# Context values of a cross-attention kernel: one float32r pass over high and low weights, halves summed by VectorE, in place of a two-pass float32 product copied by ScalarE

## The chip, the cores and the metric

One core of one Trainium2 chip runs the whole program. The time is the device time of one execution in microseconds (us). Three runs of the kernel before gave 727.52, 727.86 and 729.48 us; their median is 727.86 us.

## The reference, cut to what matters

B = 4 batches, T = 256 positions, C = 128 channels, 16 heads of 8, a context of S = 1601 rows of 64 channels per batch. Two layers, each attention and then a feed-forward block of eight experts; layer 0 has causal self attention and cross attention, layer 1 cross attention alone.

```python
qc = _heads(x @ Wcq + bcq)
kc = _heads(cross_input @ Wck + bck)
vc = _heads(cross_input @ Wcv + bcv)            # 1601 x 64 times 64 x 128: the values that the change is about
attc = jnp.einsum('bhqd,bhkd->bhqk', qc, kc) * scale
y = y + jnp.einsum('bhqk,bhkd->bhqd', jax.nn.softmax(attc, axis=-1), vc)
...
x = x + jnp.tanh(g_xattn[0]) * _L0_xattn_ref(_layernorm(x), ctx_512, ...)
x = x + jnp.tanh(g_ffn[0]) * _L0_ffn_ref(_layernorm(x), ...)     # softmax gate, top 2 of 8 in groups, silu
x = x + jnp.tanh(g_xattn[1]) * _L1_xattn_ref(_layernorm(x), ctx_512, ctx_512, ...)
x = x + jnp.tanh(g_ffn[1]) * _L1_ffn_ref(_layernorm(x), ...)     # sigmoid gate, top 2, gelu, a shared expert
```

## The kernel before, in words

**Phases and cycles.** The work is cut into eight phases F, each one layer of one batch; two batches are in flight (lanes), so the layers of the phases run 0, 0, 1, 1, 0, 0, 1, 1. Within a phase the attention runs in cycles, 224 in all: a cycle k is one tile of 128 keys (13 per batch, the last of 65) for one of two groups of heads. TensorE makes the scores of cycle k with eight float32r products (`score_cycle`, L1272), ScalarE takes their exponentials in two pieces (L749: a wide one of 1536 columns and a narrow one of 512), and TensorE multiplies the exponentials of the cycle before by the values (`value_cycle`, eight products in two passes each, L1303). `score_cycle(k)` begins with a wait for the wide exponential of cycle k-1 (L1267). When a group of heads is complete, VectorE turns the accumulator and divides (`output`, L986 to L1003; the turn is L992, and it releases `acc_read`); the first `value_cycle` of the next group waits for `acc_read` (L1297).

**Side steps.** All other work of a phase (the feed-forward of the phase before, and keys, values and queries for the phase after) is cut into steps, in lists written by hand (`FIRST`, `FIRST_REST`, `SECOND`, `MIDDLE`, `RESTART`, `FINISH`, L155 to L189). `side_slots` (L204) spreads a list evenly over the slots of a phase, two to a cycle: after the scores and after the values. A step whose kind stands in `UNPLACED` (L192) takes no place of its own; it shares the slot of the step that follows. Phases 0 and 4 hold the list of the second batch of a layer, or of a restart; F = 1, 2, 5 and 6 run MIDDLE, F = 3 and F = 4 RESTART, F = 0 SECOND. Each engine takes its parts of the steps strictly in this order; no engine skips an instruction that waits.

**Two spare banks.** Nearly every side step of TensorE writes one of two PSUM banks, `spare0` and `spare1`, in turn (`SPARE_PLACE`, L223 to L229). `spare_take` (L426) makes TensorE wait until the result of the step two before, in the same bank, was read; the reader, VectorE or ScalarE, releases it with `spare_free` (L442).

**The values step.** `VALUES` are the context values of the next phase. Before, there are four steps per phase of up to four key tiles each: TensorE multiplies float32 context by float32 weights (`cv_w`, L1441 to L1444, two passes per tile), and ScalarE copies 512 columns from the spare bank into `v_cross` (tile `vo`, L791 to L801).

**Neighbours on VectorE.** `key_split` has four parts over the 1601 keys of the next phase: the maximum (L904), the minimum with its bounds (L906 and L889 to L898), the rounding to high parts (L914), the low parts (L916); after the last SyncE places the keys by DMA. The layer norm is a chain of small operations (L860 to L876) in three steps. `route1` (L1063 to L1026) chooses the experts of layer 1.

**A rarely taken body.** `exact_max` (L1308) on TensorE reads a flag and jumps (L1314) over a body of some 260 to 400 instructions, nine times in the program.

```python
for n, (kt, rows) in enumerate(value_tiles(i)):
    mm = pe.matmul(ps[0:rows, n * C:n * C + C], cxT[lane][:, kt * P:kt * P + rows].bitcast(F32),
                   cv_w[layer_of(F + 1)][:], start=True, stop=True, skip_group_check=True)
```

## Time and profile before

| | before |
|---|---|
| runs, us | 727.52, 727.86, 729.48 |
| profiled execution, us | 728.57 |
| its span on the chip, us | 726.6 |
| TensorE busy | 602.6 us, 83% of the span, 6711 instructions |
| VectorE busy | 352.2 us, 48%, 1071 instructions |
| ScalarE busy | 504.0 us, 69%, 610 instructions |
| GpSimd busy | 11.6 us, 2% |
| DMA | 38.11 MB, mean 52 GB/s |
| instructions in TensorE's program | 16,401 |

The span is what lies between the first and the last record of the trace; 2 us of the profiled execution lie outside it. A TensorE row shows pipelined products, so its "busy" holds overlap. Times in the trace are microseconds from the start of the span. An idle time in square brackets stands before the row, with the work that ended it; "issue" means that the trace shows no work that was waited for. The granted clock is 1.00 at 2.4 GHz and 0.50 at 1.2 GHz.

### The profile page before, as it was taken

The numbers are of one execution on the slowest core, as the hardware profiler recorded it, in microseconds if no ns is written. First come the engines' busy times: TensorE is split into PE (matmuls) and PEld (weight loads), VectorE is DVE, ScalarE is ACT, GpSimd is POOL, SyncE is SP. The second block draws the span as 40 slices with busy tenths as digits, with TensorE's granted clock in tenths as the row PEclk, the third lists the DMA queues.
The fourth block names the chain that finished last, engine by engine and source line by source line (L and its number), as shares of the span: only waits on it lengthen the run. The fifth ranks groups of instructions, "written<-read, shape, count | busy, mean of one in ns | idle before, by whom it ended". The sixth has DMA issues, their size and how long they took to land. (4 is left out here: it accounts for less than half of the span.)

```text
span 726.6 us, 16235 instructions
## 1 busy us (share of the span) xinstructions
PE 602.6 (83%) x6711; PEld 333.8 (46%) x6711; DVE 352.2 (48%) x1071; ACT 504.0 (69%) x610; POOL 11.6 (2%) x32
## 2 busy tenths in 40 slices
PE   2758896899989998798887978899978999778755
PEld 1434452456535554344443445456634565334334
DVE  6542360565515754447534574267532675213355
ACT  2429885766798558798576884876678756898821
POOL 3000000000000000000000000000000000000000
PEclk9979997999999999899889997999999999999975
DMA  5365131003020030120401012000300011100000
GB/s 179 82 216 150 52 112 60 2 1 131 8 63 1 2 137 33 24 81 2 143 15 53 30 48 95 9 1 2 136 33 2 1 75 63 34 2 1 2 7 7
DMA packets 30173, 38.11 MB, mean 52 GB/s; under 512 B 10408, under 2 KB 26374, under 8 KB 30086
## 3 DMA queue, kind: packets, MB, share of 16 engines
q1 hardware_dynamic: 29510, 35.30, 14.7%
q0 software_dynamic: 576, 1.57, 0.6%
q8 instruction: 63, 1.03, 0.6%
q14 instruction: 24, 0.20, 0.1%
HBM read 6.77 MB, written 0.52 MB: 10 GB/s over the span
## 5 line engine op out<-in xcount | busy, mean ns | idle before, releaser
L749 ACT ACTIVATE probs<-score_ps 128x1536 f32<-128x1536 f32 (+1 forms) x448 | 432.4, 1012 | 135.2 <-PE score_ps L1272 112.1
L1303 PE MATMUL acc<-probs,vo 128*9 128x256 f32 (+1 forms) x3328 | 231.1, 394 | 20.4 <-ACT probs L749 10.3
L1272 PE MATMUL score_ps<-qo,ko 32*128 32x256 f32 (+1 forms) x1664 | 109.6, 338 | 41.8 <-ACT probs L749 32.3
L1303 PEld LDWEIGHTS acc<-probs,vo 128*9 128x9 f32 (+1 forms) x3328 | 72.9, 91 | 113.9 <-issue 39.3
L1272 PEld LDWEIGHTS score_ps<-qo,ko 32*128 32x128 f32 (+1 forms) x1664 | 64.8, 189 | 113.2 <-ACT probs L749 76.8
L1473 PE MATMUL spare<-xT,w13T 128*128 128x256 f32 x256 | 71.8, 404 | 5.3 <-DVE y L1074 3.3
L992 DVE STREAM_TRANSPOSE turned<-acc 128x512 f32<-128x512 f32 x24 | 17.2, 716 | 97.6 <-PE acc L1303 93.2
L1473 PEld LDWEIGHTS spare<-xT,w13T 128*128 128x128 f32 x256 | 43.5, 189 | 27.4 <-issue 9.0
L1076 DVE SCALAR_TENSOR_TENSOR y<-spare,combine,y 128x128 f32<-128x128 f32 x112 | 34.0, 346 | 22.2 <-PE spare L1499 14.6
L1478 PE MATMUL spare<-w2T,hidT 128*128 128x128 f32 x256 | 36.4, 285 | 2.0 <-DVE hidT L1204 1.8
L814 ACT ACTIVATE q_sign<-spare 128x512 f32<-128x512 f32 x32 | 19.0, 595 | 26.2 <-PE spare L1473 26.2
L1478 PEld LDWEIGHTS spare<-w2T,hidT 128*128 128x128 f32 x256 | 31.5, 191 | 10.1 <-issue 4.3
L1198 DVE SCALAR_TENSOR_TENSOR hidT<-q_sign,spare 128x512 f32<-128x512 f32 x32 | 22.0, 686 | 26.3 <-ACT q_sign L814 25.1
L1443 PE MATMUL spare<-w_cv,cxT 128*128 128x128 f32 (+1 forms) x208 | 33.2, 302 | 0.4 <-ACT vo L799 0.4
L1204 DVE SCALAR_TENSOR_TENSOR hidT<-hidT,spare 128x512 f32<-128x512 f32 x32 | 22.0, 687 | 23.1 <-PE spare L1473 22.2
L1443 PEld LDWEIGHTS spare<-w_cv,cxT 128*128 128x128 f32 (+1 forms) x208 | 27.1, 202 | 11.3 <-issue 9.6
L789 ACT ACTIVATE kf<-spare,qk_b 128x512 f32<-128x512 f32 (+1 forms) x32 | 18.7, 602 | 9.7 <-PE spare L1439 9.6
L1499 PE MATMUL spare<-wf,hidT 64*128 64x128 f32 x128 | 22.3, 341 | 1.1 <-issue 0.7
L1439 PE MATMUL spare<-cxT,w_ck 128*128 128x512 f32 (+1 forms) x64 | 20.6, 422 | 2.3 <-issue 1.7
L799 ACT ACTIVATE vo<-spare 128x512 f32<-128x512 f32 (+1 forms) x32 | 16.5, 515 | 8.5 <-PE spare L1443 7.5
L1499 PEld LDWEIGHTS spare<-wf,hidT 64*128 64x128 f32 x128 | 19.1, 239 | 4.1 <-issue 3.3
L1146 DVE TENSOR_TENSOR cxT<-spare,cxT 64x512 fp32r<-64x512 f32 (+2 forms) x20 | 9.8, 489 | 20.2 <-ACT cxT L779 19.5
(183 smaller groups left out, 509.2 us busy)
## 6 DMA issues: line engine op xcount, KB each, us to landing
ko<-kp_cross SPq DMA_DIRECT2D x26, 800.5 KB, 5.5
raw<-in_L_ffn_w_weight SPq DMA_DIRECT2D x12, 256.0 KB, 3.0
qo<-qp_cross SPq DMA_DIRECT2D x24, 128.0 KB, 2.1
cx<-in_ctx SPq DMA_DIRECT2D x4, 384.0 KB
qo_self<-qp_self SPq DMA_DIRECT2D x12, 128.0 KB, 2.3
ko_self<-kp_self POOLq DMA_DIRECT2D x12, 128.0 KB, 2.6
qo<-zeros SPq DMA_DIRECT2D x8, 128.0 KB, 2.2
xs<-in_x SPq DMA_DIRECT2D x4, 128.0 KB, 3.1
```

The source lines that it names most:

```text
L749: act.activation(dst, src, ACT.Exp, scale=SCALE).then_inc(probs_ready, 1)
L814: act.activation(gate_tanh, ps[:], ACT.Tanh, scale=0.5).then_inc(tanh_ready, 1)
L1076: ins = dve.scalar_tensor_tensor(ffn[lane][:, t, :], src, combine[:, t, e:e + 1], ffn[lane][:, t, :], ALU.mult, ALU.add)
L1198: spare_free(dve.scalar_tensor_tensor(hidT[:, i % 2, :, :].rearrange("p c t -> p (c t)"), gate_tanh, 1.0, ps[:], ALU.add, ALU.mult), use)
L1204: spare_free(dve.scalar_tensor_tensor(hid, hid, 0.5, ps[:], ALU.mult, ALU.mult), use)
L1272: mm = pe.matmul(score_ps[0:keys, at:at + nq], k_op[rows, PAIR * g + n, kt * P:kt * P + keys], q_op[rows, PAIR * g + n, q0:T], start=(n == ...
L1303: mm = pe.matmul(acc[32 * i:32 * i + D + 1, T * n + q0:T * n + T], v_op[0:keys, kt, h, :], probs[0:keys, k % PROBS, at:at + nq], start=(kt ...
L1439: mm = pe.matmul(ps[:, 0:c1 - c0], ck_w[layer_of(F + 1)][:, n, :], cxT[lane][:, c0:c1], start=(n == 0), stop=(n == 1))
L1443: mm = pe.matmul(ps[0:rows, n * C:n * C + C], cxT[lane][:, kt * P:kt * P + rows].bitcast(F32), cv_w[layer_of(F + 1)][:], start=True, stop= ...
L1473: mm = pe.matmul(ps[:, n * T:n * T + T], w13T[:, 4 * i + 2 * (kind == "up") + n, :], xT[:], start=True, stop=True, skip_group_check=True)
L1478: mm = pe.matmul(ps[:, t * C:t * C + C], hidT[:, i % 2, n, t * P:t * P + P], w2T[:, 2 * i + n, :], start=(n == 0), stop=(n == 1), skip_gro ...
L1499: mm = pe.matmul(ps[:, n * T + t * C:n * T + t * C + C], gelu[rows, c, t * P:t * P + P], wf2[rows, c, :], start=True, stop=True, skip_grou ...
```

## The change

The weights of the values (`cv_w`) become two float32r halves side by side, high and low parts, 128 by 2 by 128. One float32r pass of 256 columns per key tile takes the place of a float32 product of 128 columns in two passes. A PSUM bank of 512 columns now holds two key tiles, not four, so there are seven values steps per phase instead of four, each with one VectorE `tensor_reduce` that adds the high and low products while it reads PSUM and writes `v_cross`. ScalarE's copies go. `placed` takes values steps 0, 2 and 4 out of the count of places, so that four of the seven are counted, and the three share the slot of the step behind them. The lists keep their text: in MIDDLE, `VALUES[0:1]`, `[1:2]`, `[2:3]` and `[3:]` now stand for steps 0, 1, 2 and 3 to 6 of seven.

At the start of the program the raw value weights go to buffers of their own; ScalarE makes the high part and VectorE the low part of layer 0's, VectorE both of layer 1's, and the waits on `weights_ready`, `perm_ready` and `late_ready` each count one more. The tile of zeros shrinks from 256 to 64 columns and is broadcast when the queries are placed. TensorE's program has 16,196 instructions after the change. Lines of the changed kernel are 18 to 20 higher than those of the kernel before where TensorE's code stands, and 2 higher in VectorE's helpers.

```diff
-    return [(kt, P if kt < KT - 1 else LAST) for kt in range(4 * bank, min(4 * bank + 4, KT))]
+    return [(kt, P if kt < KT - 1 else LAST) for kt in range(2 * bank, min(2 * bank + 2, KT))]
...
-VB = -(-KT // 4)
+VB = -(-KT // 2)
...
+def placed(step):
+
+    kind, i = step
+    return kind not in UNPLACED and not (kind == "values" and i % 2 == 0 and i < VB - 1)
...
-    places = sum(kind not in UNPLACED for kind, _ in steps)
+    places = sum(placed(step) for step in steps)
...
-        at += step[0] not in UNPLACED
+        at += placed(step)
...
-        cv_w = [sb(f"w_cv{l}", [2 * CC, C]) for l in range(2)]
+        cv_w = [sb(f"w_cv{l}", [2 * CC, 2, C], F32R) for l in range(2)]
...
-                sp.wait_ge(weights_ready, 4)
-                sp.wait_ge(perm_ready, 2)
+                sp.wait_ge(weights_ready, 5)
+                sp.wait_ge(perm_ready, 3)
...
+                    act.activation(cv_w[0][:, 0, :], qk_raw["cv"], ACT.Copy).then_inc(weights_ready, 1)
...
-                elif kind == "values":
-                    if i == 0:
-                        wait_positive(act, probs_used, FIRST_UNIT[max(F, 0)] // 2)
-                        if F == 0:
-                            spare_read(act, (F, "turn", TURNS - 1))
-                    tiles = value_tiles(i)
-                    k0, n, rows = tiles[0][0], len(tiles), tiles[0][1]
-                    ps = spare_wait(act, use)
-                    spare_free(act.activation(v_cross[lane][0:rows, k0:k0 + n, :, 0:D],
-                                              ps[0:rows, 0:n * C].rearrange("p (t h d) -> p t h d", t=n, h=H),
-                                              ACT.Copy), use)
...
+                    dve.wait_ge(weights_ready, 5)
+                    dve.tensor_tensor(cv_w[0][:, 1, :], qk_raw["cv"], cv_w[0][:, 0, :].bitcast(F32), ALU.subtract)\
+                       .then_inc(perm_ready, 1)
...
+                    link(dve.tensor_copy(cv_w[1][:, 0, :], qk_raw["v1"]))
+                    dve.tensor_tensor(cv_w[1][:, 1, :], qk_raw["v1"], cv_w[1][:, 0, :].bitcast(F32), ALU.subtract)\
+                       .then_inc(late_ready, 1)
...
+                elif kind == "values":
+                    if i == 0:
+                        wait_positive(dve, probs_used, FIRST_UNIT[max(F, 0)] // 2)
+                        if F == 0:
+                            spare_read(dve, (F, "turn", TURNS - 1))
+                    tiles = value_tiles(i)
+                    k0, n, rows = tiles[0][0], len(tiles), tiles[0][1]
+                    ps = spare_wait(dve, use)
+                    parts = ps[0:rows, 0:2 * n * C].rearrange("p (t two h d) -> p t h d two", two=2, h=H, d=D)
+                    spare_free(dve.tensor_reduce(v_cross[lane][0:rows, k0:k0 + n, :, 0:D], parts, AX.X, ALU.add), use)
...
-                    pe.wait_ge(loaded_cross, 16 * CROSS_LOADS)
+                    pe.wait_ge(weights_ready, 5)
+                    pe.wait_ge(perm_ready, 3)
...
-                        mm = pe.matmul(ps[0:rows, n * C:n * C + C], cxT[lane][:, kt * P:kt * P + rows].bitcast(F32),
-                                       cv_w[layer_of(F + 1)][:], start=True, stop=True, skip_group_check=True)
+                        mm = pe.matmul(ps[0:rows, 2 * n * C:2 * n * C + 2 * C], cxT[lane][:, kt * P:kt * P + rows],
+                                       cv_w[layer_of(F + 1)][:].rearrange("i n c -> i (n c)"), start=True, stop=True,
+                                       skip_group_check=True)
```

The order of VectorE in phase 0, cycles 19 to 22, behind the signs of the queries (`k_range` the extremes of the keys, `vo` the values, `kp_cross` the split keys). Before:

```order
L934 TENSOR_SCALAR q_sign<-qf_cross 128x256
L935 TENSOR_SCALAR q_sign<-qf_cross 128x256
L904 TENSOR_REDUCE k_range<-kf 128x1
L906 TENSOR_REDUCE k_range<-kf 128x1
L892 TENSOR_TENSOR k_range<-k_range 128x1
L893 TENSOR_SCALAR bounds<-head_of,k_range 128x16
L894 TENSOR_SCALAR bounds<-head_of,k_range 128x16
L895 TENSOR_SCALAR bounds<-head_of,k_range 128x16
L896 TENSOR_SCALAR bounds<-head_of,k_range 128x16
L914 CAST kp_cross<-kf 128x1601
L916 TENSOR_TENSOR kp_cross<-kf,kp_cross 128x1601
```

and with the change:

```order
L1186 TENSOR_REDUCE vo<-spare 128x32x8
L906 TENSOR_REDUCE k_range<-kf 128x1
L1186 TENSOR_REDUCE vo<-spare 128x32x8 x3
L908 TENSOR_REDUCE k_range<-kf 128x1
L894 TENSOR_TENSOR k_range<-k_range 128x1
L895 TENSOR_SCALAR bounds<-head_of,k_range 128x16
L896 TENSOR_SCALAR bounds<-head_of,k_range 128x16
L897 TENSOR_SCALAR bounds<-head_of,k_range 128x16
L898 TENSOR_SCALAR bounds<-head_of,k_range 128x16
L1186 TENSOR_REDUCE vo<-spare 128x32x8 x2
L916 CAST kp_cross<-kf 128x1601
L1186 TENSOR_REDUCE vo<-spare 65x16x8
```

Seven reductions into `vo` now stand among the four parts of the key split: one ahead of the maximum, three between maximum and minimum, two behind the bounds and one behind the rounding, and the low parts (L918) follow.

The order of VectorE at the head of phase 4, cycles 129 to 131, from the end of the expert choice (`combine`) to the bounds, with the output of a group of heads (`turned`, `recip`, `part_y`, `y`) in it. Before:

```order
L1026 TENSOR_TENSOR combine<-e_rank,red_r 128x2x8
L992 STREAM_TRANSPOSE turned<-acc 128x512
L994 RECIPROCAL recip<-turned 128x16
L998 TENSOR_TENSOR part_y<-turned,recip 128x128
L1002 TENSOR_TENSOR y<-y,part_y 128x2x8x8
L904 TENSOR_REDUCE k_range<-kf 128x1
L906 TENSOR_REDUCE k_range<-kf 128x1
L892 TENSOR_TENSOR k_range<-k_range 128x1
L893 TENSOR_SCALAR bounds<-head_of,k_range 128x16
L894 TENSOR_SCALAR bounds<-head_of,k_range 128x16
```

and with the change:

```order
L1028 TENSOR_TENSOR combine<-e_rank,red_r 128x2x8
L1186 TENSOR_REDUCE vo<-spare 128x32x8
L906 TENSOR_REDUCE k_range<-kf 128x1
L1186 TENSOR_REDUCE vo<-spare 128x32x8
L994 STREAM_TRANSPOSE turned<-acc 128x512
L996 RECIPROCAL recip<-turned 128x16
L1000 TENSOR_TENSOR part_y<-turned,recip 128x128
L1004 TENSOR_TENSOR y<-y,part_y 128x2x8x8
L1186 TENSOR_REDUCE vo<-spare 128x32x8
L908 TENSOR_REDUCE k_range<-kf 128x1
L894 TENSOR_TENSOR k_range<-k_range 128x1
```

Two reductions and the maximum over 1601 keys now stand ahead of the turn of the accumulator, and a third reduction stands behind the output.

The order of VectorE in phase 1, in the layer norm ahead of the next queries (`rs_t` and `rstd` are its inverse square root, `xn` the normed input, `xT` its transpose); Before:

```order
L871 TENSOR_TENSOR rs_t<-rstd 128x2
L872 SCALAR_TENSOR_TENSOR rs_t<-rs_t,var 128x2
L873 SCALAR_TENSOR_TENSOR rstd<-rs_t,rstd 128x2
L871 TENSOR_TENSOR rs_t<-rstd 128x2
L872 SCALAR_TENSOR_TENSOR rs_t<-rs_t,var 128x2
L873 SCALAR_TENSOR_TENSOR rstd<-rs_t,rstd 128x2
L871 TENSOR_TENSOR rs_t<-rstd 128x2
L872 SCALAR_TENSOR_TENSOR rs_t<-rs_t,var 128x2
L873 SCALAR_TENSOR_TENSOR rstd<-rs_t,rstd 128x2
L876 TENSOR_SCALAR xn<-xs,mv,rstd 128x128 x2
```

and with the change:

```order
L1186 TENSOR_REDUCE vo<-spare 128x32x8
L873 TENSOR_TENSOR rs_t<-rstd 128x2
L874 SCALAR_TENSOR_TENSOR rs_t<-rs_t,var 128x2
L875 SCALAR_TENSOR_TENSOR rstd<-rs_t,rstd 128x2
L873 TENSOR_TENSOR rs_t<-rstd 128x2
L874 SCALAR_TENSOR_TENSOR rs_t<-rs_t,var 128x2
L875 SCALAR_TENSOR_TENSOR rstd<-rs_t,rstd 128x2
L1186 TENSOR_REDUCE vo<-spare 128x32x8
L873 TENSOR_TENSOR rs_t<-rstd 128x2
L874 SCALAR_TENSOR_TENSOR rs_t<-rs_t,var 128x2
L875 SCALAR_TENSOR_TENSOR rstd<-rs_t,rstd 128x2
L878 TENSOR_SCALAR xn<-xs,mv,rstd 128x128 x2
```

Two of the seven reductions now stand within the layer norm, ahead of the first and the third of its rounds (L873 to L875).

## Rows read from the trace of the kernel before

**Rows 1.** The page of the profile: engines' busy time, the instruction queue, a DMA.

```profile
PE 602.6 (83%) x6711; PEld 333.8 (46%) x6711; DVE 352.2 (48%) x1071; ACT 504.0 (69%) x610; POOL 11.6 (2%) x32
...
q8 instruction: 63, 1.03, 0.6%
...
qo<-zeros SPq DMA_DIRECT2D x8, 128.0 KB, 2.2
```

**Rows 2.** Groups by line: engine, operation, out<-in, count | busy us, mean ns | idle before.

```profile
L799 ACT ACTIVATE vo<-spare 128x512 f32<-128x512 f32 (+1 forms) x32 | 16.5, 515 | 8.5 <-PE spare L1443 7.5
...
L904 DVE TENSOR_REDUCE k_range<-kf 128x1 f32<-128x1601 f32 x8 | 14.5, 1816 | 0.5 <-DVE q_sign L935 0.4
...
L914 DVE CAST kp_cross<-kf 128x1601 fp32r<-128x1601 f32 x7 | 6.9, 992 | 0.4
...
L942 DVE TENSOR_REDUCE span<-spare 16x1 f32<-16x256 f32 x12 | 5.0, 417 | 0.4
```

**Rows 3.** Stretches F=0, 3, 4, a bare one: length; busy by engine; clock; DMA; GB/s.

```profile
93.44:104.69 11.25, 10.51 (x127) 6.08 (x128) 8.74 (x14) 9.34 (x13) 0.00 (x0) 1.00 0.14 48
333.91:347.41 13.50, 11.07 (x131) 6.48 (x132) 11.60 (x26) 13.31 (x17) 0.00 (x0) 1.00 0.01 1
418.78:431.86 13.08, 9.57 (x98) 5.89 (x98) 10.78 (x27) 11.43 (x15) 0.00 (x0) 0.87 0.01 1
641.05:651.33 10.28, 7.71 (x121) 3.28 (x122) 0.00 (x0) 9.69 (x10) 0.00 (x0) 1.00 0.01 2
```

**Rows 4.** Timeline of TensorE in phase 0: start, length, engine, line, count, idle.

```profile
95.30 1.16 PE L1443 MATMUL spare<-w_cv,cxT 128*128 128x128 f32 x8
...
100.42 0.43 PE L1443 MATMUL spare<-w_cv,cxT 128*65 128x128 f32 x2
...
102.09 0.51 PE L1272 MATMUL score_ps<-qo,ko 32*128 32x256 f32 x8 [0.25 <-ACT probs L749]
...
104.14 0.51 PE L1272 MATMUL score_ps<-qo,ko 32*128 32x256 f32 x8 [0.36 <-ACT probs L749]
```

**Rows 5.** Timeline of VectorE in phase 0, the key split.

```profile
96.21 1.82 DVE L904 TENSOR_REDUCE k_range<-kf 128x1 f32<-128x1601 f32 x1 [0.21 <-DVE q_sign L935]
...
100.53 0.23 DVE L896 TENSOR_SCALAR bounds<-head_of,k_range 128x16 f32<-128x16 f32 x1
```

**Rows 6.** Timeline of VectorE in phase 3, where the expert choice ends.

```profile
339.21 1.82 DVE L904 TENSOR_REDUCE k_range<-kf 128x1 f32<-128x1601 f32 x1
```

**Rows 7.** Timeline of ScalarE in phase 3, the wide exponential of cycle 102.

```profile
343.26 1.49 ACT L749 ACTIVATE probs<-score_ps 128x1536 f32<-128x1536 f32 x1
```

**Rows 8.** Timeline of VectorE in phase 4: the turn and the maximum behind it.

```profile
423.53 0.72 DVE L992 STREAM_TRANSPOSE turned<-acc 128x512 f32<-128x512 f32 x1
...
425.10 1.81 DVE L904 TENSOR_REDUCE k_range<-kf 128x1 f32<-128x1601 f32 x1
```

**Rows 9.** Timeline of VectorE in phase 2: the last expert, the layer norm's end.

```profile
271.22 0.61 DVE L1076 SCALAR_TENSOR_TENSOR y<-spare,combine,y 128x128 f32<-128x128 f32 x2 [1.25 <-PE spare L1478]
...
275.63 0.60 DVE L876 TENSOR_SCALAR xn<-xs,mv,rstd 128x128 f32<-128x128 f32 x2
```

**Rows 10.** Timeline of TensorE in phase 2: the transpose of the normed input.

```profile
276.56 0.44 PE L1356 MATMUL spare<-ident,xn 128*128 128x128 f32 x2
```

**Rows 11.** The jump over the rarely taken body, all nine.

```profile
L1314 PEldq COMPARE_BRANCH  x9: 317/405/3291, 28.2 to 624.4; - x9
```

**Rows 12.** Timeline of TensorE behind the jump of phase 0.

```profile
113.78 0.80 PE L1272 MATMUL score_ps<-qo,ko 32*128 32x256 f32 x8 [3.63 <-issue]
...
116.89 1.46 PE L1303 MATMUL acc<-probs,vo 128*9 128x256 f32 x11 [1.36 <-issue]
```

**Rows 13.** Timeline of TensorE behind the jump of phase 5.

```profile
544.61 0.84 PE L1303 MATMUL acc<-probs,vo 128*9 128x256 f32 x9 [2.79 <-issue]
```

**Rows 14.** Stretches at the lower clock, in phase 4 and phase 3.

```profile
425.78:429.19 3.41, 3.41 (x24) 2.12 (x16) 3.31 (x5) 1.95 (x3) 0.00 (x0) 0.50 0.00 0
357.51:367.75 10.24, 9.06 (x68) 5.13 (x68) 3.52 (x10) 3.88 (x4) 0.00 (x0) 0.50 0.12 35
```

More of the change, by code:

```diff
@@ L332, in flamingo @@
         q_parts = [sb("qp_self", [P, 2, T], F32R), sb("qp_cross", [P, 2, T], F32R)]
-        zeros = sb("zeros", [P, T])
+        zeros = sb("zeros", [P, ZEROS])
         k_range = sb("k_range", [P, 2, 3])
@@ L566, in _ @@
                 load(qk_raw["ck"][CC * half:CC * half + CC, :], Wck, loaded_cross)
-                load(cv_w[0][CC * half:CC * half + CC, :], Wcv, loaded_cross)
+                load(qk_raw["cv"][CC * half:CC * half + CC, :], Wcv, loaded_cross)
             load(v_w[:], Wv, loaded_cross)
@@ L632, in place_queries @@
                 for c, part in enumerate(Q_PART):
-                    src = zeros[:] if part == ZERO else q_parts[a][:, part, :].bitcast(F32)
-                    sp.dma_start(part_rows(operands(F, a)[1], c), src)\
-                      .then_inc(q_placed[a], 16)
+                    dst = part_rows(operands(F, a)[1], c)
+                    if part == ZERO:
+                        src = zeros[:].unsqueeze(1).to_broadcast([P, T // ZEROS, ZEROS])
+                        dst = dst.rearrange("p j (n w) -> p j n w", w=ZEROS)
+                    else:
+                        src = q_parts[a][:, part, :].bitcast(F32)
+                    sp.dma_start(dst, src).then_inc(q_placed[a], 16)
             def place_shift(F, a):
```

11 lines of the change are left out of this document (6 added, 5 removed).

## The prediction

> **What bounds the kernel now.** I read the page first [rows 1]: TensorE is busy 602.6 us of 726.6, ScalarE 504.0, VectorE 352.2. By shares VectorE has room, and the change moves work to it from the two fuller engines. A share is a mean over stages, so the next view is the stretches in which the values are made [rows 3]. In a stretch with nothing but attention, five cycles take 10.28 us, **2.05 us a cycle**, with ScalarE busy 9.69 of it and VectorE idle. In the stretches with the values VectorE is anything but idle: 8.74 us of 11.25 in phase 0, 11.60 of 13.50 in phase 3, 10.78 of 13.08 in phase 4. There the key split runs on it, and the values step lies beside the key split in all three. So the question is not how much VectorE has to do but where the new reductions stand in its queue, and who waits for them. TensorE does: it has two spare banks, and values step n+2 cannot start before step n has been read out. The order lists and the timelines [rows 4 to 10] answer that.
>
> **Prices.** The groups by line [rows 2] give them. A VectorE reduction of 256 PSUM columns takes 417 ns (L942) and one of 1601 columns 1816 ns (L904): (1816 - 417) / (1601 - 256) = 1.04 ns a column, so a reduction of 512 columns takes 417 + 256 x 1.04 = **0.68 us**, the last one of 256 columns 0.42. Per phase that is 6 x 0.68 + 0.42 = 4.5 us, for eight phases 36 us added to VectorE. Below that no row goes; pairs 128 columns apart are shown by no row, so the upper bound is two clocks a column, 0.15 + 512 x 2.08 / 1000 = 1.2 us. I take 0.68, as L942 reads PSUM and is nearest.
> Here the cast of the keys, 992 ns for the same 1601 columns (L914), shows that a reduction runs at half the pace of a copy. The Trainium skill, VectorE: DVE Perf Modes, section Rules for kernel authors, says of a reduction on a hot path that it is the slowest operation of VectorE and that one should restructure. That speaks against this change, and the two rows agree with it; it gives no other sum than the 0.68 us.
> TensorE: eight passes of L1443 take 1.16 us [rows 4], 0.145 us a pass. Of 26 passes a phase 13 go, 13 x 0.145 = 1.9 us, if a pass of twice the columns takes no longer; nothing goes if it takes twice as long. I take 1.6 us a phase, near the former, as eight scores products of 256 columns take 0.51 [rows 4]. ScalarE loses its 32 copies, 16.5 us, 2.1 us a phase [rows 2].
>
> **Phase 0** (cycles 19 to 22), down VectorE's new order. The signs end at 96.00, 0.21 us before the maximum [rows 5]. Then values 0 to 96.7, the maximum (1.82) to 98.5, values 1 to 99.2, 2 to 99.9, 3 to 100.6; minimum and bounds took from 96.21 + 1.82 = 98.03 to 100.53 + 0.23 = 100.76, so 2.8 with the gap behind them, to 103.4; values 4 to 104.1. TensorE cannot start step 6 before that: 104.2, where it started its last values at 100.42 [rows 4]. From that step to the scores of cycle 22 lay 102.09 - 100.42 - 0.25 = 1.42 us of work, less 0.1 for the shorter step, then 0.5 for the scores: the wide exponential of cycle 22 at 106.0, that of cycle 23 one cycle later, 108.1. The stretch ended with its beginning at 104.69 [rows 3]. **+3.4 us.** The waits of 0.25 and 0.36 for exponentials [rows 4] are used up in this. Before, it was ScalarE that freed the bank, and it had nothing long in its queue.
>
> **Phase 3** (cycles 100 to 103). The maximum begins at 339.21 [rows 6], so VectorE is free then: values 0 to 339.9, maximum 341.7, values 1 to 342.4, 2 to 343.1, minimum and bounds to 345.9, values 3 to 346.6. TensorE's step 5 waits for that, and the scores of cycle 102 stand behind it: 346.6 + 0.2 for the step + 0.5 for the scores = 347.3 for the wide exponential that came at 343.26 [rows 7]. **+4.0 us.**
>
> **Phase 4** (cycles 129 to 132). VectorE is free at 423.53 [rows 8], and now values 0, the maximum and values 1 stand ahead of the turn of the accumulator, for which the next group's values wait. Values 0 to 424.2, maximum 426.0, values 1 to 426.7; the output takes 425.10 - 423.53 = 1.57, to 428.3; values 2 to 429.0, minimum and bounds 431.8, values 3 to 432.5. Step 5 waits for it; scores behind it, wide exponential of cycle 131 at 433.2, of cycle 132 at 435.3, against 431.86, the end of the stretch. **+3.4 us.**
>
> **Phases 1, 2, 5, 6.** The last expert's sum ends at 271.22 + 0.61 and the norm at 275.63 + 0.60 [rows 9], a chain of 4.4 us. Values 1 and 2 now stand in it: 1.4 us more. TensorE came to the transpose of the normed input at 276.56 without a wait [rows 10], 0.3 us after it was ready. Now it is ready at 277.6, 1.05 later. Against that stand 1.6 us saved on TensorE in each of the four phases, and the 1.25 us for which VectorE and TensorE wait for each other ahead of the last expert [rows 9], which an earlier values step fills. From -1.5 to +1.05 each, -6 to +4.2 in all; I take **+1**, as the chain on VectorE has no slack here.
> In the prologue the extra subtraction and seven reductions are covered by a wait of TensorE for its code, and the later ones by key placing: 0, between -1 and +1.5. The two small copies in the setup step lie where VectorE is free: 0. The zeros now go out in rows of a quarter of the length; their DMA landed after 2.2 us [rows 1], is the fourth part of the queries, and the shift is placed behind it, so 0; if it landed twice as late and were waited for, +2.2 at a phase's start.
>
> **The clock.** After TensorE stood still (3.63 us [rows 12], 2.79 [rows 13]) stretches at a granted 0.50 follow, 3.41 and 10.24 us long [rows 14]. Phases 0 and 3 ran at 1.00 [rows 3] and now hold waits of about 3 us each. A bare cycle's 7.71 / 5 = 1.54 us of TensorE becomes 3.1, 1 us more than a cycle; for 3.41 us that is 1.2 each. **+2**, between 0 and +6.
>
> **Code.** TensorE's program gets 205 instructions shorter, so the places at which it is cut into pieces move. The instruction queue moved 63 packets and 1.03 MB [rows 1], 16.3 KB a packet; at 64 bytes an instruction in the compiled program that is 256 instructions. The nine jumps of TensorE took 317 to 3291 ns, with 405 in the middle [rows 11]: dear ones are those whose target lay in a packet that was not there. Behind a jump, dear or cheap, a second wait follows where the target stood close to a packet's end: 1.36 us [rows 12], 2.79 [rows 13]. Counting the jumps in both compiled programs, the target in phase 0 moves away from such an end (-2.5 with the lower clock behind it), so do those in phase 3 (-2.5) and 5 (-3); that of phase 4 no longer skips a packet (-1.5), and that of phase 1 comes to lie four instructions ahead of an end (+3). **-6.5**, between 0 and -10.
> The Trainium skill, Runtime: NRT & Kernel Launch, section Instruction fetch mechanics, says that crossing such a block is mostly hidden and that a taken jump out of the window at hand forces a fetch. By the first half the sum has no code term; rows 13 speak against it, rows 11 for the second half.
>
> **Sum.** 3.4 + 4.0 + 3.4 + 1 + 2 - 6.5 = +7.3. Against the profiled execution of 728.57 that is 735.9; the median of the runs lies 0.7 lower, so **735**. A measurement of this kernel can tell 0.3%, 2.2 us, from no change: 725.7 to 730.0 counts as the same.
>
> **Rivals.**
> *Savings come off (faster), chance 0.17.* VectorE takes the reductions in its gaps, TensorE and ScalarE lose 1.6 and 2.1 us a phase, and the stretches shrink towards their cycles: -2 in phase 0, -1.2 in phase 3, -2 in phase 4, -1.5 in each of four others, -11 in all, 717. For it: ScalarE is busy 13.31 of 13.50 in phase 3 [rows 3]. Against: the orders put 1.8 and 2.8 us of key split between reductions that TensorE waits for. It decides for this case if TensorE's steps 3, 5 and 6 find their bank free.
> *They cancel, 0.12.* The code term at its bound, -10, and the four middle phases at -1.5 instead of +1 in sum: about 728.
> *No code term, 0.14.* The pieces stay hidden or move elsewhere: 735 + 6.5 = 741.5.
> *A dear reduction, 0.07.* At 1.2 us each the chains in phases 0, 3 and 4 and in the four middle phases grow by 0.5 for each reduction in them, five, four, four and four times two: 21 x 0.5 = 10.5, 745.5.
> My forecast has the other 0.50.
>
> **Range and chances.** From 719 (over half of the first rival out, 0.11) to 745 (the last one half out, with a tail, 0.06): 0.83 inside. Faster by over 0.3%: the first rival and 0.02 of the second, 0.19. Within 0.3%: the rest of the second and 0.03 of the forecast's lower end, 0.13. Slower: 0.68.
>
> **What would show it.** The reduction at 0.68 us; TensorE idle before its values steps in phases 0 and 3, released by VectorE, some 3 us each; the wide exponentials of cycles 23, 102 and 132 later by 3 to 4 us against the cycles ahead of them; a jump in phase 1 followed by a wait of 2 to 3 us, none in phase 5. I am wrong if TensorE finds its banks free in phases 0, 3 and 4, or if the stretches at the lower clock end up shorter by more than these waits add.

## The result, and the profile after

The changed kernel takes **762.0 us** in the median (760.81 to 766.02), the kernel before 728.0 beside it: a ratio of 1.047, interval 1.044 to 1.050, 34 us slower. The forecast was 735 with a range up to 745; the sign was right, the size was not. The profiled execution has a span of 760.1 us.

The groups by line of the changed kernel (engine, operation, out<-in, count | busy us, mean ns of one | idle before, released by):

```profile
L1462 PE MATMUL spare<-w_cv,cxT 128*128 128x256 f32 (+1 forms) x104 | 29.6, 380 | 18.0 <-DVE vo L1186 17.8
L1186 DVE TENSOR_REDUCE vo<-spare 128x256 f32<-128x512 f32 (+1 forms) x56 | 35.3, 650 | 7.0 <-PE spare L1462 4.7 <-DVE q_sign L937 0.2
L1374 PE MATMUL spare<-ident,xn 128*128 128x128 f32 x32 | 8.5, 356 | 24.9 <-DVE xn L878 23.2 <-DVE cxT L1154 1.7
```

VectorE's 56 reductions are 35.3 us, as priced (36). Two rows are new in kind. TensorE stood still for 17.8 us ahead of the values products until a reduction was done; that is the wait the prediction walked through. And it stood still for 23.2 us ahead of the transposes of the normed input until the norm was done (8.8 us in the kernel before). The 14.4 us more all stand in phases 1, 2, 5 and 6. That is the wait it nearly left out.

The same stretches in both kernels, each from the beginning of one wide exponential to that of another, so that the cycles in them are the same. Of the changed kernel, phases 0, 3 and 4 (they answer to [rows 3]), then the feed-forward norm and the first expert of phases 1 and 2, then the attention norm of phase 2 (columns: length; busy of TensorE, its weight loads, VectorE, ScalarE, GpSimd; granted clock; DMA share; GB/s):

```profile
93.15:108.61 15.46, 10.89 (x114) 5.10 (x114) 12.74 (x21) 7.75 (x9) 0.00 (x0) 0.89 0.12 36
353.94:373.04 19.10, 13.33 (x118) 6.51 (x119) 15.51 (x33) 11.84 (x13) 0.00 (x0) 0.73 0.07 26
445.23:463.24 18.01, 11.00 (x89) 5.51 (x93) 15.48 (x34) 9.96 (x12) 0.00 (x0) 0.62 0.00 1
141.09:157.75 16.66, 14.63 (x125) 8.09 (x126) 8.64 (x36) 8.95 (x13) 0.00 (x0) 0.80 0.00 1
...
235.82:249.85 14.03, 12.22 (x96) 7.19 (x97) 6.72 (x31) 7.22 (x11) 0.00 (x0) 0.76 0.00 1
283.39:301.48 18.09, 15.24 (x148) 8.47 (x149) 10.87 (x35) 9.69 (x10) 0.00 (x0) 0.81 0.10 31
```

The last three of these stretches in the kernel before:

```profile
138.57:152.10 13.53, 12.73 (x124) 7.41 (x125) 6.01 (x27) 9.33 (x13) 0.00 (x0) 0.87 0.01 2
223.82:232.72 8.90, 8.56 (x96) 5.25 (x96) 3.92 (x19) 7.21 (x10) 0.00 (x0) 1.00 0.01 2
266.16:281.13 14.97, 13.88 (x163) 8.34 (x163) 8.40 (x31) 10.78 (x14) 0.00 (x0) 1.00 0.00 1
```

Phases 0, 3 and 4 became 4.2, 5.6 and 4.9 us longer, the two feed-forward stretches 3.1 and 5.1, the attention stretch 3.1. VectorE is busier by its reductions; ScalarE's share fell; and the granted clock fell in every one of them. Cut so from end to end, in a table worked out from the beginnings of all 224 wide exponentials of both traces, the 33.6 us by which the last of them is later against the first are made up as follows:

| stretch | predicted, us | measured, us |
|---|---|---|
| values beside the key split, phases 0, 3, 4 | +3.4, +4.0, +3.4, lower clock +2 | +4.2, +5.6, +4.9 |
| phases 1, 2, 5, 6, feed-forward norm to the first expert | in the +1 | +3.1, +5.1, +1.6, +4.9 = **+14.7** |
| phases 1, 2, 5, 6, attention norm and queries | in the +1 | +2.2, +3.1, +1.9, +3.2 = **+10.5** |
| jumps and what follows them (the late stretches), phases 0 to 6 | -2.5, +3, 0, -2.5, -1.5, -3, 0 | -1.4, +4.3, -0.5, +0.1, -5.7, -4.0, -0.1 = -7.3 |
| all else | 0 | +1.0 |

Stretches are read from one traced execution of each kernel; those of e4, e7, e9 and e12 below (737.20, 766.61, 737.87 and 740.56 us) are the slowest of their kernel's runs, the last two of a slower group, and that of e2 (746.61 us) is one of its two faster runs, so totals go by the medians.

**The walk of phase 0 holds.** TensorE's values steps there in the changed kernel (start, length, engine, line, count, idle before), where rows in between are the scores and values of the cycles:

```profile
96.65 0.50 PE L1462 MATMUL spare<-w_cv,cxT 128*128 128x256 f32 x2 [0.47 <-DVE vo L1186]
99.11 0.50 PE L1462 MATMUL spare<-w_cv,cxT 128*128 128x256 f32 x2 [1.95 <-DVE vo L1186]
...
103.83 0.33 PE L1462 MATMUL spare<-w_cv,cxT 128*65 128x256 f32 x1 [2.14 <-DVE vo L1186]
```

The last step, predicted for 104.2, starts at 103.83 in a trace that is 0.3 us ahead at the start of this stretch. The scores behind it then take 0.80 instead of 0.51, at the lower clock, and with that the 3.4 of the walk become 4.2. In phases 3 and 4 the places hold too. The step that the walk follows there starts at 366.46 and 458.77:

```profile
366.46 0.79 PE L1462 MATMUL spare<-w_cv,cxT 128*128 128x256 f32 x2 [0.69 <-DVE vo L1186]
...
458.77 0.79 PE L1462 MATMUL spare<-w_cv,cxT 128*128 128x256 f32 x2 [1.53 <-DVE vo L1186]
```

Counted from the moment at which VectorE is free for the key split, at 359.22 and 449.97 here and at 339.21 and 423.53 in the kernel before, that is 346.45 and 432.33 in the times of the kernel before; the walk had 346.6 and 432.5.

**The miss.** TensorE in phase 2 of the changed kernel, around the feed-forward norm:

```profile
237.03 0.50 PE L1462 MATMUL spare<-w_cv,cxT 128*128 128x256 f32 x2
237.46 0.51 PE L1290 MATMUL score_ps<-qo,ko 32*128 32x256 f32 x8
239.78 0.44 PE L1374 MATMUL spare<-ident,xn 128*128 128x128 f32 x2 [1.80 <-DVE xn L878]
240.15 1.05 PE L1321 MATMUL acc<-probs,vo 128*9 128x256 f32 x16
241.13 1.02 PE L1381 MATMUL spare<-router_w,xT 128*128 128x8 f32 x4
242.08 0.80 PE L1290 MATMUL score_ps<-qo,ko 32*128 32x256 f32 x8
242.81 2.07 PE L1493 MATMUL spare<-xT,w13T 128*128 128x256 f32 x4
244.81 1.90 PE L1321 MATMUL acc<-probs,vo 128*9 128x256 f32 x16
```

and VectorE there:

```profile
237.74 0.16 DVE L875 SCALAR_TENSOR_TENSOR rstd<-rs_t,rstd 128x2 f32<-128x2 f32 x1
237.94 0.69 DVE L1186 TENSOR_REDUCE vo<-spare 128x256 f32<-128x512 f32 x1
238.54 0.15 DVE L873 TENSOR_TENSOR rs_t<-rstd 128x2 f32<-128x2 f32 x1
```

Three things come together. Values step 0 takes no place of its own, so the transposes stand ahead of the values of a cycle (240.15), not behind them as before: one slot earlier. The step itself is 0.50 us long where four tiles took 1.16 [rows 4]. And the norm is 0.6 us longer by the reduction in it. TensorE waits 1.80 us; behind the wait the same products take 0.80, 2.07 and 1.90 us that take 0.51, 1.13 and 1.05 at the full clock. The lower clock did not follow every such wait. Ahead of the eight norms of these phases TensorE waits 1.42 to 2.40 us; in five of the eight stretches the lower clock follows, and three stay at 1.00 (both norms of phase 5 and the attention norm of phase 1). In the feed-forward norms of phases 5 and 6 the wait is 1.54 us in both; the first stretch stays at 1.00 and loses 1.6 us, the second has 0.75 and loses 4.9.

### The profile page after: what moved, and what is told of

Its sections match the earlier page's. It is cut to its first block and busy times, and to the rows that moved or that the text cites. A ratio compares the mean times of both kernels' runs of the same rounds, so it can differ in the third digit from the quotient of the medians.

```text
span 760.1 us, 16073 instructions
## 1 busy us (share of the span) xinstructions
PE 614.0 (81%) x6607; PEld 331.0 (44%) x6607; DVE 385.7 (51%) x1130; ACT 491.4 (65%) x579; POOL 11.4 (2%) x32
## 5 line engine op out<-in xcount | busy, mean ns | idle before, releaser
L1321 PE MATMUL acc<-probs,vo 128*9 128x256 f32 (+1 forms) x3328 | 236.6, 405 | 15.3 <-ACT probs L761 7.1
L1290 PE MATMUL score_ps<-qo,ko 32*128 32x256 f32 (+1 forms) x1664 | 112.0, 345 | 38.0 <-ACT probs L761 29.4
L1290 PEld LDWEIGHTS score_ps<-qo,ko 32*128 32x128 f32 (+1 forms) x1664 | 66.6, 194 | 112.1 <-ACT probs L761 75.8
L1493 PE MATMUL spare<-xT,w13T 128*128 128x256 f32 x256 | 75.4, 422 | 5.3 <-DVE hidT L1216 2.8
L1493 PEld LDWEIGHTS spare<-xT,w13T 128*128 128x128 f32 x256 | 46.3, 200 | 27.4 <-issue 10.8
L1462 PE MATMUL spare<-w_cv,cxT 128*128 128x256 f32 (+1 forms) x104 | 29.6, 380 | 18.0 <-DVE vo L1186 17.8
L1186 DVE TENSOR_REDUCE vo<-spare 128x256 f32<-128x512 f32 (+1 forms) x56 | 35.3, 650 | 7.0 <-PE spare L1462 4.7
L1462 PEld LDWEIGHTS spare<-w_cv,cxT 128*128 128x128 f32 (+1 forms) x104 | 18.6, 224 | 32.9 <-DVE vo L1186 20.6
L1374 PE MATMUL spare<-ident,xn 128*128 128x128 f32 x32 | 8.5, 356 | 24.9 <-DVE xn L878 23.2
```

Source lines behind the costliest of these rows:

```text
L1186: spare_free(dve.tensor_reduce(v_cross[lane][0:rows, k0:k0 + n, :, 0:D], parts, AX.X, ALU.add), use)
L1290: mm = pe.matmul(score_ps[0:keys, at:at + nq], k_op[rows, PAIR * g + n, kt * P:kt * P + keys], q_op[rows, PAIR * g + n, q0:T], start=(n == ...
L1321: mm = pe.matmul(acc[32 * i:32 * i + D + 1, T * n + q0:T * n + T], v_op[0:keys, kt, h, :], probs[0:keys, k % PROBS, at:at + nq], start=(kt ...
L1462: mm = pe.matmul(ps[0:rows, 2 * n * C:2 * n * C + 2 * C], cxT[lane][:, kt * P:kt * P + rows], cv_w[layer_of(F + 1)][:].rearrange("i n c -> ...
L1493: mm = pe.matmul(ps[:, n * T:n * T + T], w13T[:, 4 * i + 2 * (kind == "up") + n, :], xT[:], start=True, stop=True, skip_group_check=True)
```

## The experiments

Each is measured against the kernel before, run beside it; the stretches are those of the table above. Sums over the four feed-forward and the four attention stretches of phases 1, 2, 5 and 6, against the kernel before, worked out in the same way:

| kernel | feed-forward norms, us | attention norms, us |
|---|---|---|
| changed kernel | +14.7 | +10.5 |
| e1, no reductions | +2.1 | -0.1 |
| e2, slots as before, two steps in each | +0.4 | +7.9 |
| e3, TensorE kept busy | +5.5 | +8.6 |
| e4, values behind the queries | -3.6 | -1.7 |
| e11, before with moved slots | +3.5 | -1.5 |
| e12, before with longer norms | 0.0 | +2.9 |
| e13, before with both | +5.7 | +3.0 |

**e1: ScalarE copies the high products, no reductions.**

```diff
-                    parts = ps[0:rows, 0:2 * n * C].rearrange("p (t two h d) -> p t h d two", two=2, h=H, d=D)
-                    spare_free(dve.tensor_reduce(v_cross[lane][0:rows, k0:k0 + n, :, 0:D], parts, AX.X, ALU.add), use)
...
+                    parts = ps[0:rows, 0:2 * n * C].rearrange("p (t two h d) -> p two t h d", two=2, h=H, d=D)
+                    spare_free(act.activation(v_cross[lane][0:rows, k0:k0 + n, :, 0:D], parts[:, 0], ACT.Copy), use)
```

> The changed kernel, but ScalarE copies the high products of each values step out of PSUM and VectorE has no reductions; the addition of the low products is left out. Same products on TensorE, same steps in the same slots, seven copies a phase. Theory Q (the loss is VectorE's queue: reductions stand ahead of norms and key splits that TensorE waits for): the stretches of phases 0, 3 and 4 and the norms of phases 1, 2, 5 and 6 come back to those of before within 1 us each, and the total is 720 to 733 us. Rival S (the loss in the four middle phases comes from steps that moved one slot ahead, which puts the transposes of the normed input before a values product that used to cover the norm): phases 0, 3 and 4 come back (-15), the middle phases do not, 742 to 752 us.

Measured: 724.15 us (721.53 to 727.34), ratio 0.994, interval 0.9915 to 0.9966. Phase 0 stands at -1.0 against before, phases 3 and 4 at +1.6 and +1.3 (ScalarE is the fuller engine there), the eight norms at +2.0 together. So 38 us went with the reductions, though passes and slots stayed. Theory Q holds as to what is needed for the loss; that slots alone would do it (rival S) falls. The kernel is no proof that the change is worth something without its sums: its jumps alone give -7.8 us against before, more than the whole gain.

**e2: the slots of the kernel before.**

```diff
-          + LN_FFN[1:2] + VALUES[0:1] + LN_FFN[2:] + [("xT_ffn", 0), ("router0", 0)] + experts0() + LN_ATTN[0:1] + VALUES[1:2]
-          + LN_ATTN[1:2] + VALUES[2:3] + LN_ATTN[2:] + [("xT_attn", 0), ("q_cross", 0)] + VALUES[3:] + WAIT
+          + LN_FFN[1:2] + VALUES[0:2] + LN_FFN[2:] + [("xT_ffn", 0), ("router0", 0)] + experts0() + LN_ATTN[0:1] + VALUES[2:4]
+          + LN_ATTN[1:2] + VALUES[4:6] + LN_ATTN[2:] + [("xT_attn", 0), ("q_cross", 0)] + VALUES[6:] + WAIT
```

> The changed kernel, with the middle list regrouped so that values steps 0+1, 2+3, 4+5 and 6 stand where four steps stood before; every other step of phases 1, 2, 5 and 6 is back in the slot it had in the kernel before. Rival S: the middle phases lose most of their 26 us, 738 to 748. Theory Q: the norms now have two reductions in them instead of one (0.7 us more each in two norms of four phases), but TensorE has more to do while it waits: 755 to 768.

Measured: 751.0 us (746.16 to 756.86), ratio 1.034, interval 1.026 to 1.041: between the two. The feed-forward norms are back (+0.4 for +14.7) although they hold two reductions now. So the reductions alone do not make the loss there; the slots are back, and with two steps in one slot more products stand ahead of the wait (four tiles, not two), and this run does not separate the two. The attention norms are not back (+7.9 for +10.5) with the old slots, and without reductions they are (e1, -0.1): there, the reductions make most of the loss. Its stretch of the feed-forward norm in phase 2 has the full clock:

```profile
231.28:240.87 9.59, 8.47 (x92) 4.87 (x92) 5.41 (x24) 6.73 (x10) 0.00 (x0) 1.00 0.01 2
```

**e3: TensorE kept busy ahead of the norms.**

```diff
+            def keep_busy(ps, n):
+                for _ in range(n):
+                    pe.matmul(ps[:, 0:CHUNK], ck_w[0][:, 0, :], cxT[0][:, 0:CHUNK], start=True, stop=True,
+                              skip_group_check=True)
...
                 elif kind == "xT_attn":
+                    if F in (1, 2, 5, 6):
+                        keep_busy(spare_take(pe, use), 9)
                     pe.wait_ge(xn_attn, F + 2)
                 elif kind == "xT_ffn":
+                    if F in (1, 2, 5, 6):
+                        keep_busy(spare_take(pe, use), 7)
                     pe.wait_ge(xn_ffn, F)
```

> The changed kernel, with TensorE kept busy by seven and nine extra products of 512 columns ahead of each wait for a normed input in phases 1, 2, 5 and 6 (their result is overwritten). They take no longer than the waits of 1.5 to 2.4 us. Theory C (about half of the loss in these phases is the lower clock that follows the wait): no stretch at 0.50 behind the norms, and 8 to 14 us less in these phases, 747 to 755 in all if the jumps cost as before. If the clock follows something else or costs nothing: 760 to 766.

Measured: 752.02 us (750.02 to 753.18), ratio 1.032, interval 1.029 to 1.035. More work on TensorE, and 10 us less than the changed kernel. The stretch of phase 2:

```profile
234.42:245.33 10.91, 10.91 (x103) 6.64 (x104) 6.49 (x30) 7.11 (x11) 0.00 (x0) 1.00 0.01 2
```

14.03 us at a granted 0.76 became 10.91 at 1.00. All eight stretches now stand at 1.00. Over the eight norms 25.2 became 14.1: **11.1 us of the loss are the lower clock behind the wait**, 9.2 of it in the feed-forward norms. Where the changed kernel had the lower clock, the five stretches gained 1.3 to 3.1 us each, 12.1 together; where it had kept the full clock, the three lost 0.1 to 0.7. So it is the clock, and not the filling as such, that gives the time back.

**e4: values behind the queries in phases 1, 2, 5 and 6.**

```diff
-          + LN_FFN[1:2] + VALUES[0:1] + LN_FFN[2:] + [("xT_ffn", 0), ("router0", 0)] + experts0() + LN_ATTN[0:1] + VALUES[1:2]
-          + LN_ATTN[1:2] + VALUES[2:3] + LN_ATTN[2:] + [("xT_attn", 0), ("q_cross", 0)] + VALUES[3:] + WAIT
-          + shift_steps(CROSS, 3 * WAIT))
+          + LN_FFN[1:2] + WAIT + LN_FFN[2:] + [("xT_ffn", 0), ("router0", 0)] + experts0() + LN_ATTN[0:1] + WAIT
+          + LN_ATTN[1:2] + WAIT + LN_ATTN[2:] + [("xT_attn", 0), ("q_cross", 0)] + WAIT + VALUES[0:2]
+          + [("bound", CROSS)] + VALUES[2:4] + [("count", 0)] + VALUES[4:] + [("shift", 0)])
```

> The changed kernel, with all seven values steps of phases 1, 2, 5 and 6 behind the queries, between bound, count and shift, where VectorE has little to do; plain waits stand where the values stood. Theory Q: the norms are as before and the 26 us of the middle phases go, apart from up to 1 us a phase for 2.9 us of products in cycles that ScalarE bounds: 734 to 742. If the loss were in TensorE's or PSUM's share of the pass itself it would move along with the steps: 755 to 765.

Measured: 733.98 us (732.5 to 737.2), ratio 1.007, interval 1.004 to 1.010. The norms are 5.3 us better than before, for about 5 us more, in the traced execution, in the late cycles and at the jumps behind them. The reductions and the passes are all there; only their neighbours changed.

**e5: late in phases 0, 3 and 4 as well** (on top of e4).

```diff
-          + blend(VALUES + 3 * WAIT, KEY_SPLIT) + shift_steps(CROSS, 3 * WAIT))
+          + blend(6 * WAIT, KEY_SPLIT) + [("bound", CROSS)] + VALUES[0:2] + [("count", 0)] + VALUES[2:6] + [("shift", 0)]
+          + VALUES[6:])
...
-           + HIDDEN1 + blend(VALUES + WAIT, KEY_SPLIT) + [("gateT", 0)] + shift_steps(CROSS, EXPERTS1))
+           + HIDDEN1 + blend(5 * WAIT, KEY_SPLIT) + [("gateT", 0)] + shift_steps(CROSS, EXPERTS1) + VALUES)
...
-    room = n - first - (TAIL if F < PHASES - 1 else 0)
+    room = n - first - (TAIL - 4 * (side_steps(F) is RESTART) if F < PHASES - 1 else 0)
```

> The kernel of e4, and in phases 0, 3 and 4 too the values steps stand behind the key split (phase 0: between bound, count and shift, the last behind the shift; phases 3 and 4: behind the shared expert, the lists ending three slots before the phase instead of seven). Theory Q: the +4.2, +5.6 and +4.9 us of the stretches in phases 0, 3 and 4 go, 717 to 724 in all. If something other than VectorE's order held TensorE there, a part stays: above 728.

Measured: 729.91 us (728.11 to 731.28), ratio 1.002, interval 1.0001 to 1.0039. The three stretches, taken two, one and two cycles longer, stand at +1.9, -0.2 and -6.4. The +1.9 holds 4.1 us of the two cycles in which most of the values steps of phase 0 now lie; cut as in the table, phase 0 is at -2.3. So the loss beside the key split went. Part of it came back where the steps now are: +2.2 behind the experts of phase 3, and +3.9 in the three cycles ahead of the stretch of phase 4. The late stretch of phase 4 goes from -5.7 to +2.2, and its jump takes 3.34 us again (0.94 in the changed kernel). That 8 us is most of why the expected 717 to 724 was missed; as the values steps of phase 4 lie in that stretch too, how much of it is the jump is not shown.

**e6: the kernel before with the same late place in phases 1, 2, 5 and 6.**

```diff
-          + LN_FFN[1:2] + VALUES[0:1] + LN_FFN[2:] + [("xT_ffn", 0), ("router0", 0)] + experts0() + LN_ATTN[0:1] + VALUES[1:2]
-          + LN_ATTN[1:2] + VALUES[2:3] + LN_ATTN[2:] + [("xT_attn", 0), ("q_cross", 0)] + VALUES[3:] + WAIT
-          + shift_steps(CROSS, 3 * WAIT))
+          + LN_FFN[1:2] + WAIT + LN_FFN[2:] + [("xT_ffn", 0), ("router0", 0)] + experts0() + LN_ATTN[0:1] + WAIT
+          + LN_ATTN[1:2] + WAIT + LN_ATTN[2:] + [("xT_attn", 0), ("q_cross", 0)] + WAIT + VALUES[0:1]
+          + [("bound", CROSS)] + VALUES[1:2] + [("count", 0)] + VALUES[2:] + [("shift", 0)])
```

> The kernel before, with its four values steps of phases 1, 2, 5 and 6 behind the queries as in e4; passes, copies on ScalarE and everything else as before. It separates the place of the steps from the form of the product. The norms lose the cover of values products but also their length: within 1.5 us a norm. If the late place is worth something by itself, 720 to 726; if the late cycles, which ScalarE bounds, pay for the copies there (2.1 us a phase), 727 to 735.

Measured: 727.89 us (726.77 to 736.17), ratio 1.0007, interval 0.998 to 1.004: no difference, at the edge between the two expectations. The place alone is worth nothing to the old form.

**e7: 96 instructions more, to move the cuts of the program.**

```diff
+                if kind == "keys" and F in PADDED:
+                    for _ in range(6):
+                        pe.matmul(ps[:, 0:32], ident[:], ident[:, 0:32], start=True, stop=True, skip_group_check=True)
```

> The changed kernel with 96 instructions of TensorE more (24 tiny products whose result is overwritten) in phase 1, so that the places at which its program is cut into pieces of 256 move against the jumps behind them. Theory K (waits behind the jumps follow from the place of jump and target in such a piece): the late stretch of phase 1, +4.3 against before, falls to within 1 us of it or below; that of phase 3 falls by 1 to 3; in phase 4, where the jump again skips a whole piece, the 5.7 us gained are given back (within 2 us of before); in phase 5 the gain of 4 stays; in phase 6, where the target is again 21 instructions ahead of a cut, 2 to 4 us are lost. Total 758 to 768. If the jumps depend on something else, all five stretches stay as in the changed kernel within 1 us.

Measured: 759.85 us (758.65 to 766.61), ratio 1.043, interval 1.039 to 1.048. The five late stretches, against before:

| phase | changed kernel, us | e7, us | expected of e7 |
|---|---|---|---|
| 1 | +4.3 | -0.1 | within 1 of 0 or below |
| 3 | +0.1 | -5.3 | 1 to 3 less |
| 4 | -5.7 | +0.2 | given back |
| 5 | -4.0 | -4.1 | stays |
| 6 | -0.1 | +3.9 | 2 to 4 lost |

All five went the way theory K has it, phase 3 by 5.4 where 1 to 3 were expected. The row of the wait in phase 1 of the changed kernel, and where it was in e7:

```profile
217.44 1.90 PE L1321 MATMUL acc<-probs,vo 128*9 128x256 f32 x16 [4.05 <-issue]
```

```profile
219.78 1.05 PE L1322 MATMUL acc<-probs,vo 128*9 128x256 f32 x16 [0.87 <-ACT probs L762]
```

The jumps themselves, from phase 1 on: in the kernel before, the changed one, e5 and e7, those whose target lies two pieces on took 3.28 to 3.41 us (3.29 in phase 4 of the kernel before, 3.36 in phase 3 of the changed one); those to the next piece took between 0.32 and 2.47 us. Which is which comes from counting the compiled programs; a trace shows only the durations. The jump of phase 0 took 2.83 us before and 3.81 in the changed kernel, although the late stretch there became 1.4 us shorter; that is not explained.

The norms of e7 have waits like those of the changed kernel (1.40 to 2.39 us), but the lower clock fell elsewhere: the feed-forward norms of phases 1 and 6, with waits of 1.48 and 1.53 us, now stay at 1.00, and that of phase 5, with 1.54, has 0.79.

**e9: e5 with the padding of e7 in phases 1 and 6** (the same lines, `PADDED = (1, 6)`).

> The kernel of e5 with 96 instructions of TensorE more in phase 1 and 96 in phase 6, so that every jump from phase 1 on reaches the next piece of the program and has 60 instructions or more left in it. Theory K: 4 to 8 us less than e5, 711 to 719. If the pieces do not matter: like e5 plus the products, up to 2 us more.

Measured: 730.48 us (725.73 to 737.87), ratio 1.0015, interval 0.998 to 1.005. The late stretches gained (phase 1 from +4.3 to +0.6, 3 from +2.2 to -0.1, 4 from +2.2 to -0.1), but the tiny products cost 4.7 us where they stand in phase 1, as in e7. In phase 6 the two cycles with them are 7.9 us longer and run mostly at the lower clock (0.62 over them), so that figure is not a price of the products alone. The expected 711 to 719 was missed.

**e10: e5 with waits repeated that are already met, in place of products.**

```diff
+AGAIN = {k: 24 for k in (25, 26, 27, 28, 52, 53, 54)}
...
                 pe.wait_ge(probs_ready, 2 * k + 2)
+                for _ in range(AGAIN.get(k, 0)):
+                    pe.wait_ge(probs_ready, 2 * k + 2)
```

> The kernel of e5 with 84 instructions of TensorE more: waits repeated that are already met, 24 in each of seven cycles that ScalarE bounds (phase 0 behind its jump, phase 1 ahead of its own). They move the cuts of TensorE's program as the 24 products of e9 did for phases 1, 3, 4 and 5, at up to 0.7 us a cycle beside ScalarE's 2.05. Theory K: against e5 the late stretch of phase 1 loses 3 to 4.5 us, that of phase 3 about 2, that of phase 4 about 8, phase 6 gains up to 2: 714 to 721, and faster than both kernels. If the waits themselves cost their full length, 4 us more than that.

Measured: 726.69 us (724.17 to 733.23), ratio 0.998, interval 0.9955 to 1.001: 35 us less than the changed kernel, not faster than the kernel before; 714 to 721 was missed. The 168 waits stand in the trace as 84 instructions. Against e5 the late stretch of phase 3 fell by 5.8, that of phase 1 by 2.2; that of phase 4 did not fall by 8 but by 0.6 (its jump, to the next piece now, still took 2.46 us), and that of phase 6 grew by 3.2, not 2. So theory K has the sign of these stretches, and not always their size.

**e11: the kernel before, only the slots moved.**

```diff
-          + LN_FFN[1:2] + VALUES[0:1] + LN_FFN[2:] + [("xT_ffn", 0), ("router0", 0)] + experts0() + LN_ATTN[0:1] + VALUES[1:2]
-          + LN_ATTN[1:2] + VALUES[2:3] + LN_ATTN[2:] + [("xT_attn", 0), ("q_cross", 0)] + VALUES[3:] + WAIT
+          + LN_FFN[1:2] + [("values", 0)] + LN_FFN[2:] + [("xT_ffn", 0), ("router0", 0)] + experts0() + LN_ATTN[0:1] + VALUES[1:2]
+          + LN_ATTN[1:2] + VALUES[2:3] + LN_ATTN[2:] + [("xT_attn", 0), ("q_cross", 0)] + VALUES[3:] + 3 * WAIT
...
+    ahead = (("values", 0), ("values", 2)) if side_steps(F) is MIDDLE else ()
```

> The kernel before, with nothing but the slots changed: in phases 1, 2, 5 and 6 values steps 0 and 2 take no place, so that all later steps stand one or two slots ahead, as in the changed kernel; products, copies and VectorE's work as before. If the moved slots alone make the loss of the two norms (rival S): +2 to +5 us in each, 742 to 756. If it takes the reduction in the norm as well: within 1.5 us of before in each, 726 to 735.

Measured: 731.64 us (728.21 to 739.96), ratio 1.004, interval 1.002 to 1.006; 0.6 to 1.1 us in each feed-forward norm, 1.3 at most either way in an attention norm. Not alone.

**e12: the kernel before, only the norms longer.**

```diff
                 for _ in range(extra):
+                    link(dve.tensor_reduce(pair_sums[:], w13T[:, 0:4, :].rearrange("p n c -> p (n c)"), AX.X, ALU.add))
...
+                    layernorm(i, xs[batch_of(F + 1) % XS], xn_attn, int(F in (1, 2, 5, 6) and i > 0))
...
+                    layernorm(i, res, xn_ffn, int(F in (1, 2, 5, 6) and i == 2))
```

> The kernel before, with nothing but VectorE's norms of phases 1, 2, 5 and 6 longer: one reduction of 512 columns more in the feed-forward norm and two in the attention norm, where the changed kernel has them; the result is not used. If the longer norm alone makes the loss (theory Q in its plain form): +1 to +3 us in each of the eight norms, 738 to 750. If TensorE still has values products to cover it with: the feed-forward norms as before, the attention norms +0.5 to +1.5, 729 to 735.

Measured: 730.21 us (728.09 to 740.56), ratio 1.001, interval 0.9995 to 1.003. The feed-forward norms did not move at all (0.0), the attention norms by 0.1 to 1.2. Not alone either. Of the 11.1 us by which the trace is longer than that of the kernel before, 8.1 are in the last four cycles of the program, which the edit does not touch.

**e13: both together, with the old products and copies** (the diffs of e11 and e12 in one kernel).

> The kernel before with both edits of e11 and e12 (steps of phases 1, 2, 5 and 6 moved ahead, and the same reductions' length in VectorE's norms), but with the products in two passes and ScalarE's copies. Alone the two gave about 3.5 and 0 us over the four feed-forward norms and -1.5 and +2.9 over the four attention norms; the changed kernel lost 14.7 and 10.5 there. If the two together are enough (the wait passes the length from which the clock falls): feed-forward norms +8 us or more in sum, 738 to 752. If the shorter products, which leave TensorE less to do while the norm runs, are needed as well: the two add up, +3 to +7 in sum, 731 to 738.

Measured: 740.42 us (738.42 to 740.62), ratio 1.016, interval 1.012 to 1.020. The feed-forward norms come to +5.7, the attention norms to +3.0: more than the parts add up to (4.9), far less than 25.2. Neither expectation holds whole: the total lies in the range of the first, the +5.7 of the feed-forward norms below its +8. TensorE's wait in phase 2, and the stretch:

```profile
231.14 0.44 PE L1360 MATMUL spare<-ident,xn 128*128 128x128 f32 x2 [0.92 <-DVE xn L880]
```

```profile
227.40:238.09 10.69, 9.77 (x102) 6.07 (x103) 6.31 (x27) 7.60 (x11) 0.00 (x0) 1.00 0.01 2
```

With the long products (1.16 us) the wait is 0.92 us and the clock stays at 1.00; with the short ones (0.50) it is 1.80 and the clock falls. The stretch is nearly as long as that of e3, 10.69 against 10.91. Stretch by stretch the two agree within 0.6 us: the feed-forward norms of phases 1, 2, 5 and 6 lose 0.6, 1.8, 1.5 and 1.8 in e13, and 0.1, 2.0, 1.6 and 1.8 in e3. So in the feed-forward norms the loss is whole: 5.7 from moved slots and longer norm together, 9.2 from the clock. Short products mean a longer wait and less work of TensorE ahead of it; which of the two the clock follows was not separated, and no length of a wait decides it, as 1.54 us stood before either level.

## Why the prediction missed, point by point

- **Prices.** The reduction: 0.68 predicted, 0.69 us measured. Two tiles of values: four tiles take 0.73 to 0.74 us in phase 0 where they took 1.16, so 1.4 us a phase less, 1.6 predicted. ScalarE's 16.5 us went, and bought nothing.
- **Phases 0, 3 and 4.** The walk was right, place by place, to 0.2 us or better; its 10.8 and the 2 for the clock, 12.8 together, stand against 14.7. The clock is the mis-sized term: it was given to phases 0 and 3, and phase 4 has 0.62 where it had 0.87. This is read from the trace; no run filled the waits there.
- **The four middle phases: the failed step.** The forecast was +1, with bounds of -6 to +4.2, and it came to +25.2. The step said that "values 1 and 2 now stand in it", of the attention norm, and set 1.6 us of shorter products in each phase against 1.05 us of delay. Three errors are in that. The feed-forward norm holds step 0 and was not walked at all. The steps behind an uncounted values step move one slot ahead, which brings TensorE to the norm earlier; e11 and e12 show that neither this nor the longer norm does much alone, e13 that together they give 8.8. And shorter products ahead of a wait are no saving: they lengthen the wait (0.83 to 0.93 us with the long ones and 1.54 to 1.80 with the short ones, in the feed-forward norms of phases 2, 5 and 6), and through the clock (11.1 us, e3) the change paid more than the 6.4 that it was to save. The remaining 5 us or so, in the attention norms at the full clock (8.6 in e3, 3.0 in e13), were not taken apart; the four reductions behind the signs, ahead of the next steps of TensorE, are a likely place, but not shown: e4, which takes the loss away, moves all seven.
- **Code.** -6.5 predicted, -7.3 measured, but not in the places given, so the sum agrees by luck: phase 4 gave 5.7 for 1.5, phase 3 nothing for 2.5, where the jump takes 3.36 us for 2.47 (by a later count it skips a whole piece, which the first count had missed). e7 bears out that the place of the cuts matters, by the way that all five stretches went; e10 shows that the size is not settled. The Trainium skill, Runtime: NRT & Kernel Launch, section Instruction fetch mechanics, says that a taken jump out of the window of two pages stalls; the jumps counted as two pieces, at 3.28 to 3.41 us, agree.
- **Rivals.** That the savings come off: in none of the eleven stretches with reductions. That the terms cancel near 728: no. That the code gives nothing: e7 speaks against it. The dear reduction: 0.69 us.

## What to carry to other kernels

Ask of every shortened operation what stands behind it: ahead of a wait on another engine the time saved becomes wait, and here five of eight such waits were followed by a clock of 0.50. When a helper moves work to an engine with room on average, walk every place where the work lands, the small chains above all; and where steps are spread by counting them, an uncounted step moves all the others. Two edits that each cost little can cost more together, so measure them one by one and in pairs.
